# Transposes in the attention units of a vision tower, on 128 rows or on two halves of 64 rows

**Profiler page.** One profiled execution on the slowest core, in us unless ns is written; L12 is line 12 of the kernel. 1 busy time (PEld: TensorE's weight loads), 2 busy tenths in 40 slices (PEclk: granted clock), 3 DMA queues, 4 the chain that ended last, 5 costly groups with the idle time before them and its releaser, 6 DMA issues.

```text
span 769.0 us, 22040 instructions
## 1 busy us (share of the span) xinstructions
PE 675.6 (88%) x8575; PEld 585.7 (76%) x8575; DVE 533.0 (69%) x1059; ACT 435.0 (57%) x857; POOL 419.1 (55%) x379
## 2 busy tenths in 40 slices
PE   3999999999999914999999999998999978999970
PEld 3788888888888804988888898676476757999970
DVE  2899999999999932546565565598788774555544
ACT  1688888888888843445454454332633314666630
POOL 3577767767677547777777775001200304676741
PEclk9999999999999965999999999999999967999995
DMA  9775558976699639755555554300000793333324
GB/s 234 198 193 161 156 139 236 264 208 162 176 269 240 264 95 335 223 171 156 168 160 157 159 158 123 87 2 2 1 2 3 289 295 109 57 55 60 53 43 119
DMA packets 79256, 114.97 MB, mean 150 GB/s; under 512 B 9424, under 2 KB 58846, under 8 KB 78814
## 3 DMA queue, kind: packets, MB, share of 16 engines
q1 hardware_dynamic: 59806, 75.09, 34.1%
q0 software_dynamic: 14336, 35.40, 17.9%
q10 hardware_dynamic: 5058, 3.70, 1.5%
HBM read 91.91 MB, written 22.25 MB: 148 GB/s over the span
## 4 chain that ended last, share of the span: by engine, by line
PE 58%; POOL 13%; DVE 9%; DMA 6%; issue 6%; SPq 3%; ACT 3%; ACTq 0%; POOLq 0%; DVEq 0%
PE ps L417 15%; POOL rows L652 12%; PE ps L431 7%; PE ps L427 7%; PE psum L1689 7%; PE psum L1701 6%; DMA rows<-power_table,rank_row 4%; PE psum L1138 3%; SPq L1981 3%; PE psum L1124 2%; DVE tT L865 2%; PE psum L1166 2%; PE psum L1149 1%; PE psum L1187 1%; PE psum L726 1%
## 5 line engine op out<-in xcount | busy, mean ns | idle before, releaser
L726 PE MATMUL psum<-power,tT 128*128 128x192 f32 x864 | 153.1, 334 | 37.7 <-DVE tT L865 37.6
L726 PEld LDWEIGHTS psum<-power,tT 128*128 128x128 f32 x864 | 141.9, 193 | 45.9 <-issue 27.9
L652 POOL DMA_INDIRECT rows<-power_table,rank_row x144 | 136.7, 949 | 50.2 <-issue 40.8
L417 PE MATMUL ps<-dft,fold 112*64 112x97 f32 (+1 forms) x3072 | 149.0, 249 | 14.0 <-POOL fold L369 13.9
L417 PEld LDWEIGHTS ps<-dft,fold 112*64 112x64 f32 (+1 forms) x3072 | 145.0, 131 | 16.2 <-issue 14.3
L865 DVE SCALAR_TENSOR_TENSOR tT<-rows,swaps,psum 128x384 f32<-128x384 f32 x144 | 82.0, 610 | 90.5 <-ACT psum L784 82.8
L784 ACT ACTIVATE psum<-rows,swaps 128x384 f32<-128x384 f32 x144 | 78.3, 575 | 106.6 <-DMA rows<-power_table,rank_row 101.9
L376 POOL TENSOR_TENSOR ss<-uv 97x388 f32<-97x388 f32 x94 | 80.6, 879 | 74.8 <-ACT uv L459 74.8
L502 DVE TENSOR_TENSOR folded<-ps,far 112x388 f32<-112x388 f32 x192 | 98.6, 555 | 25.0 <-ACT far L447 24.9
L369 POOL TENSOR_TENSOR fold<-img 112x896 f32<-112x896 f32 x48 | 103.6, 2158 | 17.3 <-DMA img<-in_x 12.3
L519 DVE TENSOR_TENSOR uv<-ps,odd 97x388 f32<-97x388 f32 x192 | 98.0, 553 | 2.3 <-ACT odd L452 2.3
(11 more groups left out here) (179 smaller groups left out, 913.2 us busy)
## 6 DMA issues: line engine op xcount, KB each, us to landing
img<-in_x SPq DMA_DIRECT2D x48, 784.0 KB, 5.3
power<-in_w_tok SPq DMA_DIRECT2D x3, 1728.0 KB, 10.2
power<-in_w SPq DMA_DIRECT2D x8, 579.0 KB, 7.3
power<-in_w SPq DMA_DIRECT2D x4, 1152.0 KB, 10.8
power_table<-power SPq DMA_DIRECT2D x3, 776.0 KB
rows<-power_table,rank_row POOLq DMA_INDIRECT x144, 3.0
power_table<-power SPq DMA_DIRECT2D x3, 632.0 KB
power_table<-power SPq DMA_DIRECT2D x8, 176.0 KB, 5.0
```

What stands on the lines that cost most here:

```text
L417: last = pe.matmul(ps1[cols, j % 2, i, col:col + FREQ], pixels[:, cols], dft[:, part * FREQ:(part + 1) * FREQ], start=True, stop=True)
L652: pool.indirect_dma_start(out=rows[:, n % RING, half, :], out_offset=None, in_=table[0:RING_END[RING_OF_BIN[2 * q + half]] if chunk < PLAI ...
L726: last = pe.matmul(ps[:, TOKEN_BANK(q), 0:DIM], points[:, n % SWAPPED, c, s].rearrange("p h b -> p (h b)"), wt[:, c, s, chunk, :], start=( ...
```

**Timings so far.**

| what | value |
|---|---|
| median of 3 runs | 769.89 us (768.67 to 773.22) |
| span of the profiled execution | 769.0 us |
| PE busy | 675.6 us (88%) |
| DVE busy | 533.0 us (69%) |
| ACT busy | 435.0 us (57%) |
| share of the chain in L1175 and L1197, of 484 to 620 us | 4.7% and 4.6% |
| first attention, value projection of its first unit starts | 488.5 us |
| second attention, value projection of its first unit starts | 561.5 us |

**Reference program.**

```python
scores = jnp.einsum('bqhd,bkhd->bhqk', q, k) / scale
scores = jnp.where(causal, scores, -jnp.inf)
attn = jax.nn.softmax(scores, axis=-1)
out = jnp.einsum('bhqk,bkhd->bqhd', attn, v).reshape(b, s, H * HS)
return out @ W_proj + b_proj
...
attn = jax.nn.softmax(jnp.einsum('bhnd,bhmd->bhnm', q, k) * scale, axis=-1)
a = jnp.einsum('bhnm,bhmd->bhnd', attn, v)
```

**Modification.** Each transpose of 128 rows becomes two of 64 rows, one over the upper and one over the lower half of the partitions. Their results go to the same columns of two PSUM banks, 2 and 3. The weighted sums move to bank 1, where the transposed weights were. The outputs are turned against a permutation instead of an identity, so that the 34 used rows of a half come first. Because bank 3 is now shared by the value projection and both kinds of transposes, and bank 2 by both kinds of transposes, four waits are added on PE. Not shown are the new constant `used_first` (128 x 64) in the list of inputs and its buffer in SBUF.

```diff
@@ -41,6 +41,8 @@
 LANES = 4
 LANE = P // LANES
 HS = HPH * SEQ
+ROW_HALF = P // 2
+HALF_USED = ROW_HALF // LANE * SEQ
 SCALE = HEAD ** -0.5
 EXPERTS, HIDDEN, TOPK = 8, 768, 2
 HT = HIDDEN // P
@@ -99,10 +101,13 @@
+    half_pos = np.arange(ROW_HALF) % LANE
+    used_first = np.argsort(half_pos >= SEQ, kind="stable")
+    used_first = np.tile(np.arange(ROW_HALF)[:, None] == used_first[None, :], (2, 1)).astype(np.float32)
...
@@ -990,7 +995,7 @@
     G = AUNITS
 
 
-    SCORE_BANK, TURN_BANK, VALUE_BANK, V_BANK, BACK_BANK, OWN_BANK = 0, 1, 2, 3, 3, 4
+    SCORE_BANK, VALUE_BANK, TURN_BANK, V_BANK, BACK_BANK, OWN_BANK = 0, 1, 2, 3, 3, 4
     X_BANK, K_BANK, QK_BANK, OUT_BANK = (0, 3), (1, 4, 5), (6, 7, None, 2), 4
 
     raw_in = [S(f"raw_in{c}") for c in range(NC)] if not L1 else None
@@ -1007,6 +1012,9 @@
     if not L1:
         W["z_added"] = z_done
     lanes = xT[0:KH].rearrange("p h (b s) -> p h b s", s=LANE)
+    row_halves = (slice(0, ROW_HALF), slice(ROW_HALF, P))
+    half_banks = psum[:, TURN_BANK:BACK_BANK + 1, 0:LANES * ROW_HALF].rearrange(
+        "p a (n c) -> p a n c", n=LANES)
 
     def images_of(c):
 
@@ -1131,6 +1139,7 @@
                 pe.wait_ge(xT_done, 2 * min(NC, -(-(u + 1) * UT // TC)))
             at_least(pe, v_out, u)
             at_least(pe, oT_done, u - 4)
+            at_least(pe, pT_done, u - 2)
             for g in range(2):
                 for h in range(2):
                     rows = KH if L1 else KH + h
@@ -1170,10 +1179,14 @@
 
         def p_transposes(u):
             pe.wait_ge(exped, u + 1)
+            pe.wait_ge(v_out, min(G, u + 3))
             at_least(pe, pT_done, u)
+            at_least(pe, oT_done, u - 2)
             for n in range(LANES):
-                last = pe.transpose(psum[0:HS, TURN_BANK, n * P:(n + 1) * P],
-                                    s[:, u % 4, n * HPH:(n + 1) * HPH, :].rearrange("p h t -> p (h t)"), W["identity"])
+                for half, rows in enumerate(row_halves):
+                    last = pe.transpose(half_banks[0:HS, half, n],
+                                        s[rows, u % 4, n * HPH:(n + 1) * HPH, :].rearrange("p h t -> p (h t)"),
+                                        W["identity"][rows, rows])
             last.then_inc(p_tr, 1)
 
         def values(u):
@@ -1192,10 +1205,13 @@
         def o_transposes(u):
             pe.wait_ge(o_done, u + 1)
             pe.wait_ge(v_out, min(G, u + 5))
+            pe.wait_ge(pT_done, min(G, u + 3))
             at_least(pe, oT_done, u)
             for n in range(LANES):
-                last = pe.transpose(psum[0:KH, BACK_BANK, n * P:(n + 1) * P],
-                                    o[:, u % 2, n * HPH:(n + 1) * HPH, :].rearrange("p h d -> p (h d)"), W["identity"])
+                for half, rows in enumerate(row_halves):
+                    last = pe.transpose(half_banks[0:KH, half, n],
+                                        o[rows, u % 2, n * HPH:(n + 1) * HPH, :].rearrange("p h d -> p (h d)"),
+                                        W["used_first"][rows, :])
             last.then_inc(o_tr, 1)
 
 
@@ -1248,7 +1264,7 @@
             pe.wait_ge(pT_done, G)
             for c in range(NC + 1):
                 if c < NC:
-                    busy_work(pe, W, psum[:, VALUE_BANK + 1, :], (0, 2, 0)[c])
+                    busy_work(pe, W, psum[:, BACK_BANK, :], (0, 2, 0)[c])
                     t_transposes(c)
                 if c >= 1:
                     router_logits(c - 1)
@@ -1297,15 +1313,16 @@
         def copy_pT(u):
             act.wait_ge(p_tr, u + 1)
             at_least(act, av, u - 1)
-            act.activation(pT[:, u % 2, :], psum[0:HS, TURN_BANK, 0:LANES * P], ACT.Copy).then_inc(pT_done, 1)
+            act.activation(pT[:, u % 2, :].rearrange("p (n a c) -> p a n c", n=LANES, a=2), half_banks[0:HS], ACT.Copy
+                           ).then_inc(pT_done, 1)
 
         def copy_oT(u):
             act.wait_ge(o_tr, u + 1)
-            turned = psum[0:KH, BACK_BANK, 0:LANES * P].rearrange("p (g h r t) -> p h g r t", g=2, h=2, r=LANES)
+            turned = half_banks[0:KH].rearrange("p a (g h) c -> p h g a c", h=2)
             for h in range(2):
                 last = act.activation(
-                    xT[0:KH, h, u * UT:(u + 1) * UT].rearrange("p (g r t) -> p g r t", g=2, r=LANES),
-                    turned[:, h, :, :, 0:SEQ], ACT.Copy)
+                    xT[0:KH, h, u * UT:(u + 1) * UT].rearrange("p (g a c) -> p g a c", g=2, a=2),
+                    turned[:, h, :, :, 0:HALF_USED], ACT.Copy)
             last.then_inc(oT_done, 1)
 
         if L1:
```

More of the change, by code:

```diff
@@ L104, in constants @@
     e = np.arange(EXPERTS)
-    return {"dft": dft, "dft_rows": dft_rows, "rank_row": np.ascontiguousarray(rank_row), "swaps": swaps, "rank": rank, "causal": causal, "spread": spread, "own_v": own_v, "identity": np.eye(P, dtype=np.float32),
+    return {"dft": dft, "dft_rows": dft_rows, "rank_row": np.ascontiguousarray(rank_row), "swaps": swaps, "rank": rank, "causal": causal, "spread": spread, "own_v": own_v, "identity": np.eye(P, dtype=np.float32), "used_first": used_first,
             "ring_pos": pe[1:].reshape(BINS // 2, 2, 1, DIM).repeat(BATCH, 2).transpose(1, 2, 0, 3).reshape(
@@ L1914, in experts @@
     return program_sync, program_pool, program_tensor, program_scalar, program_vector
-INPUTS = ["dft", "dft_rows", "rank_row", "swaps", "ring_pos", "cls_pos", "causal", "spread", "own_v", "identity", "own", "before", "all_ones", "iota",
+INPUTS = ["dft", "dft_rows", "rank_row", "swaps", "ring_pos", "cls_pos", "causal", "spread", "own_v", "identity", "used_first", "own", "before", "all_ones", "iota",
           "lanes", "spare_row", "token_no", "multiples", "not_past", "x", "cls", "w_tok", "b_tok",
@@ L1957, in build @@
         shared = {}
-        for name, shape in (("identity", [P, P]), ("own", [KH, HPH]), ("before", [P, P]), ("all_ones", [P, P]),
+        for name, shape in (("identity", [P, P]), ("used_first", [P, ROW_HALF]), ("own", [KH, HPH]), ("before", [P, P]), ("all_ones", [P, P]),
                             ("iota", [P, MT]), ("lanes", [P, P]), ("spare_row", [P, 1]), ("token_no", [P, TT]), ("multiples", [P, TT]), ("not_past", [P, EXPERTS, EXPERTS]),
```

**Predicted.** PE alone was taken to pace the second attention's steady part, DVE nearly so the first. Savings of 2.0, 0.4 and 0.2 us summed to 2.6 us, giving 767.2 us, range 764.3 to 770.6 us.

**After the run.** The changed kernel takes 778.55 us (median of 12 runs, 772.26 to 786.29), the kernel before 770.02 us (median of 12 runs, 768.03 to 774.10). The medians stand 8.5 us apart. One run of the changed kernel, the longest, is left out of the ratio as disturbed.

A forecast was written before the change was run, and what follows sets the result against it.

The forecast's parts named there:

- the added waits cost little: Both attentions: output transposes wait for ACT's copy, ending just in time; PE waits some 0.9 us only where DVE sets the pace.
- Halves side by side: Transpose stages on PE: two 64-row halves overlap, so a stage takes 0.40 us instead of 0.57, 0.17 us less.
- The strongest way to slower: Transpose stages: halves run one after the other, 0.7 us a stage, 774 us in all; slower by over 0.5% had chance 0.09.
- The copy on ACT "ends just in time": Output transposes: the 0.60 us weights' copy starts some 0.1 us after the weighted sums begin, which take about 0.8 us.
- 2.0 us had been forecast: Second attention: twelve transpose stages in the chain, each 0.17 us shorter, save 2.0 us.
- The first attention's 0.6 us: First attention: 0.4 us saved up to DVE's last mask addition, then 0.2 us in the last output transposes.
- the sum of 2.6 us: Whole kernel: savings of 2.0 us in the second attention and 0.4 and 0.2 us in the first.

**Why the prediction was wrong.**

**The main cause.** The kernel got 6.9 us slower because the granted clock of PE falls from 2.4 to 1.2 GHz at the end of the first attention and stays there for some 20 us. From 532 to 548 us of that stretch PE is always busy, and each stage takes nearly twice as long (weighted sums 1.44 us in place of 0.80). The first attention takes 59.7 us in place of 52.5. With 2.6 us of useless matmuls put ahead of the two new gaps, the changed kernel went from a ratio of 1.0089 to 1.0007, with a whole clock there, the first attention back at 52.6 us and a mean granted clock of 0.946 to 0.954 over its ten runs. The profiled execution is not an odd one: the mean granted clock was 0.932 to 0.947 over the 11 runs of the changed kernel that the ratio counts, ten of them at 0.944 or below, and 0.945 to 0.955 over 31 runs of the kernel before. The mean does not say where in the kernel the clock was lost; the run with the useless matmuls does, as only the first attention differs in it. TensorE: Matmul & The Clock Gate in the Trainium skill (Part 1, What's actually happening) says that "the default state is throttled, and activity releases the throttle". The trace agrees as far as it goes from 1.00 up to a thin stretch to 0.50 behind it and to 1.00 again after steady work, but this release took some 20 us of it.

**The step that failed.** The prediction said that the added waits cost little, since where PE waits some 0.9 us in the first attention DVE sets the pace anyway. It priced the pauses as waiting time and put their effect on the clock at nothing. For the chain of waits it was nearly right: up to the last unit's mask the first attention took 34.4 us after and 34.5 us before. But PE paused 1.14 us in the middle of the first attention and 1.20 us again at its last unit, the clock halved behind the second pause, and the stages behind it cost 7.2 us. The waits themselves were not free either: with the waits alone and full-row transposes the attentions took 2.2 us more in the profile (54.0 and 48.6 us against 52.5 and 47.9), though the timed ratio of 1.0004 (0.9978 to 1.0029) doesn't resolve it. The kernel before has a thin stretch at the same place (2.41 us of work in 4 us, one pause of 1.29 us), a place to watch.

**What makes the clock fall.** This stays open in part. The waits alone, with full-row transposes, kept the clock whole with pauses of 0.99 and 0.63 us, ratio 1.0004, and none of ten timed runs has a mean clock below 0.949. So the waits are not enough. With half-row transposes and ACT's copy put ahead of the exponent the pauses before the output transposes are gone, yet the clock fell for some 7 us; but that order adds a pause of 0.80 us for DVE ahead of the one of 1.49 us, so that it does not take the pauses away. With each half-row stage issued twice, pauses as with the waits alone and PE busy as long as with full rows, the clock fell for about 3.4 us in the one execution profiled. This points to the half-row form itself, but does not show it: with the useless matmuls in the first attention the clock fell at the end of the second one, behind pauses of 0.59 and 0.63 us, where the changed kernel has the same instructions and the same pauses and kept its clock. What is shown is that short stages and pauses together lose it in the first attention, and that more work on PE ahead of the pauses keeps it.

**Halves side by side.** The prediction said that the two halves overlap and a stage goes from 0.57 to 0.40 us. They do overlap: 0.36 us for the weights and 0.43 us for the outputs. TensorEngine Tiling (Array Packing) in the Trainium skill (Key Properties) says that different tiles can load weights and multiply in parallel. The trace agrees: eight half-row transposes send as many columns through as four full-row ones (8 x 64 and 4 x 128), and end sooner (0.36 against 0.57 us). The strongest way to slower, halves one after the other, did not come about.

**The copy on ACT "ends just in time".** Its end was right and what follows it was left out. The copy ends at 520.21 us, 0.16 us ahead of the weighted sums (520.37), but the output transposes start at 520.47, 0.26 us behind the copy. That is 0.10 us of waiting in each steady step. It comes with the waits: the kernel with the waits alone has the same 0.1 us, the kernel before has none. So an output stage saves 0.04 us and not 0.17, a weight stage 0.21. With six stages of either kind in the chain of the second attention that makes 1.5 us (an estimate from these rows); it gained 1.6 us where 2.0 us had been forecast. That mechanism was right and its size near.

**The first attention's 0.6 us.** It was given as 0.4 us before the last unit and 0.2 us behind it. Measured: 0.1 us before the last unit in the changed kernel. DVE's period was 4.68 us again, so it is DVE that limits here, as foreseen. With ACT's copy ahead of the exponent that part took 34.1 us, the 0.4 us forecast. Of the part behind it nothing can be read under the fallen clock; with the useless matmuls in place the whole first attention took 52.6 us against 52.5, no gain. Even with the clock held at the ends of both attentions the sum of 2.6 us was not reached: short stages with PE kept at work gave 0.9 us in the profile, useless work included, and a ratio of 1.0017 (0.9985 to 1.0049).

**The start.** In the profiled pair 3.8 us more went by ahead of the attentions. That is most likely scatter: with the new constant alone the ratio was 0.9996 and the attention began earlier than before, at 486.6 us, and two half-row kernels began it at 487.6 and 488.2 us.

**What to carry to other kernels.**

Before shortening stages of PE or adding waits on it, look up the thinnest stretch in the windows with the granted clock: here stages cut by 0.2 us and a new pause of 1.2 us turned into 20 us at half the clock. When a loss shows up, read the granted clock before the waits, and of more than one execution. When two uses are put into one bank, follow the wait that this adds through the in-order queue of the engine that frees the bank; here a copy stood behind an exponent that it had nothing to do with. A few matmuls in PE's idle time that write what is written anyway are a cheap test of whether a loss is the clock's.

**What the runs showed of the hardware.**

- The clock fell behind pauses of 1.20 and 1.49 us of PE in half-row kernels, and did not behind pauses of 1.29 us (kernel before) and 0.99 us (the waits alone) in full-row kernels. But the length of the pause did not decide it: in the changed kernel itself a pause of 1.14 us at 510 us left it whole, and pauses of 0.59 and 0.63 us at the end of the second attention left it whole in one profiled execution and came just before a fall in another, of the same instructions.
- Once fallen it came back at different times though PE was busy: after some 20 us in the changed kernel, some 7 us with the copy ahead of the exponent, and about 3.4 us with the stages twice.
- A PE that is busy by the records can lose the clock as well. In the kernel before, between the router's transposes and products, it goes to 0.50 at the end of a window with 3.80 us of 4 busy:

```profile
612.00:616.00 4.00, 3.80 (x34) 3.74 (x34) 1.95 (x13) 2.06 (x4) 1.85 (x2) 0.99 0.42 119
616.00:620.00 4.00, 4.00 (x17) 3.56 (x17) 2.04 (x18) 0.39 (x1) 0.00 (x0) 0.50 0.70 186
```

- Two groups of 64 rows work side by side: eight transposes of 64 columns in 0.36 us, against 0.57 us for four of 128 columns, loads of weights included.
- From the end of ACT's copy to the first transpose that waits for it passed 0.26 us in the steady steps and 0.14 us behind the pause of 1.14 us.
- ACT's copy of 102 x 512 values takes 0.60 us whether it reads one bank or two.
